# Projecting q and k in three tiles of three heads, with the additive one carried in spare rows

**Profiler page.** How to read it: one execution, slowest core, us unless ns; L and a number is a source line. 1 busy time by engine, 2 the same in 40 slices (tenths; PEclk the granted TensorE clock), 3 DMA queues, 4 the chain that set the end, 5 groups by cost and what they waited for, 6 DMA issues and landing times.

```text
span 284.6 us, 11661 instructions
## 1 busy us (share of the span) xinstructions
PE 255.6 (90%) x4106; PEld 192.0 (67%) x4107; DVE 224.4 (79%) x732; ACT 172.1 (60%) x464; POOL 163.2 (57%) x201
## 2 busy tenths in 40 slices
PE   7289979999999999999999998898687999999970
PEld 3154546576676666766767766687576999999960
DVE  6937697998899898999998999597974676666650
ACT  2036547666576676676676665656965676667730
POOL 3940505415459478388383383976989964554551
PEclk9759999999999999999999999999999999999996
DMA  6801000591712704503103021614464344444310
GB/s 182 234 0 40 2 2 2 152 271 38 210 48 82 220 3 132 170 14 87 59 31 126 2 89 69 182 46 132 140 204 150 100 145 129 113 121 130 110 31 0
DMA packets 21568, 28.46 MB, mean 100 GB/s; under 512 B 3327, under 2 KB 16515, under 8 KB 21520
## 3 DMA queue, kind: packets, MB, share of 16 engines
q1 hardware_dynamic: 17920, 19.26, 24.9%
q0 software_dynamic: 3296, 8.41, 8.2%
q10 hardware_dynamic: 304, 0.13, 0.2%
HBM read 15.38 MB, written 10.64 MB: 91 GB/s over the span
## 4 chain that ended last, share of the span: by engine, by line
PE 60%; DVE 10%; POOL 6%; issue 5%; DMA 3%; SPq 1%; ACT 1%; POOLq 1%; DVEq 0%
PE ps L864 15%; PE ps L940 9%; PE ps L968 9%; PE ps L878 6%; PE ps L828 4%; DVE phi L1233 4%; PE ps L868 4%; PE ps L892 3%; PE ps L900 2%; PE ps L907 2%; POOL sorted_rows L510 2%; PE ps L919 2%; DMA rin<-sorted_rows 2%; PE ps L934 2%; DMA sorted_rows<-rec,pos 1%
## 5 line engine op out<-in xcount | busy, mean ns | idle before, releaser
L624 ACT ACTIVATE ebuf<-ps 128x512 f32<-128x512 f32 x128 | 69.5, 595 | 39.1 <-PE ps L868 38.2
L1233 DVE SCALAR_TENSOR_TENSOR phi<-ebuf,ps 128x512 f32<-128x512 f32 x128 | 81.4, 677 | 12.1 <-ACT ebuf L624 11.2
L864 PE MATMUL ps<-qk,proj_w 64*128 64x512 f32 x384 | 62.1, 428 | 3.0 <-DVE phi L1233 2.7
L687 ACT ACTIVATE gT<-ps,b_cols 128x128 f32<-128x128 f32 x156 | 44.6, 368 | 17.0 <-PE ps L940 13.9
L968 PE MATMUL ps<-w_sb,gT 128*128 x312 | 42.2, 278 | 4.2 <-DVE y L1526 2.8
L968 PEld LDWEIGHTS ps<-w_sb,gT 128*128 128x128 f32 x312 | 37.9, 192 | 6.1 <-issue 5.9
L575 POOL DMA_INDIRECT out<-yo,tok x27 | 27.2, 1007 | 23.5 <-DVE yo L1542 22.3
L864 PEld LDWEIGHTS ps<-qk,proj_w 64*128 64x128 f32 x384 | 31.1, 185 | 13.5 <-issue 3.7
L510 POOL DMA_INDIRECT sorted_rows<-rec,pos x32 | 32.8, 1024 | 8.5 <-issue 7.5
L878 PEld LDWEIGHTS ps<-phi 128*32 128x32 f32 x2048 | 22.2, 112 | 20.9 <-issue 11.8
L878 PE MATMUL ps<-phi 128*32 128x32 f32 x2048 | 29.4, 199 | 0.0
(11 more groups left out here) (204 smaller groups left out, 455.1 us busy)
## 6 DMA issues: line engine op xcount, KB each, us to landing
rin<-sorted_rows SPq DMA_DIRECT2D x39, 192.5 KB, 2.5
vbd<-vals SPq DMA_DIRECT2D x32, 68.0 KB
w1b<-in_L_ffn_w SPq DMA_DIRECT2D x4, 512.0 KB, 4.1
w_sb<-in_L_ffn_w SPq DMA_DIRECT2D x8, 256.0 KB, 4.4
sorted_rows<-pad_rec SPq DMA_DIRECT2D x9, 192.5 KB, 6.0
x_all<-in_L_attn_x SPq DMA_DIRECT2D x2, 256.0 KB, 4.2
w1b<-in_L_ffn_b SPq DMA_DIRECT2D x1, 512.0 KB, 5.6
sorted_rows<-rec,pos POOLq DMA_INDIRECT x32, 3.3
```

The costliest lines, as they stand in the source:

```text
L624: nc.scalar.activation(ebuf[:, h % 2, j, :], x_ps[h % 2][:, j, :], ACT.Exp, scale=1.0 / SHRINK, bias=math.log(SHRINK) - 1.0).then_inc(s_ex ...
L687: last = nc.scalar.activation(gT[:, b, c_, :], h_ps[b][:, j, i * P:(i + 1) * P], ACT.Gelu, bias=b1_cols[:, bass.ds(e * FC + c_, 1)])
L864: mm(x_ps[h % 2][:, j, :], proj_w[rows, w_part, j, h % HH, :], qk_of(g, part, j)[rows, :], start=w_part < part, stop=False)
L1233: last = v.scalar_tensor_tensor(out=phi[:, h % 4, j, :], in0=ebuf[:, h % 2, j, :], scalar=SHRINK, in1=x_ps[h % 2][:, j, :], op0=ALU.min, o ...
```

**Starting point.**

| | before |
|---|---|
| median of 3 runs | 287.41 us (286.74 to 288.19) |
| profiled execution, its span | 286.61 us, 284.6 us |
| TensorE matmul busy | 255.6 us (90%) |
| VectorE busy | 224.4 us (79%) |
| ScalarE busy | 172.1 us (60%) |
| GpSimd busy | 163.2 us (57%) |
| chain of waits: TensorE, VectorE | 60%, 10% |

**Reference program.**

```python
h = _layernorm(x) * (1 + ca) + sa
qkv = h @ w_qkv.T                      # q, k, v: 8 heads x 16
qp = elu(einsum('bhcsd,hdf->bhcsf', q, proj)) + 1.0     # proj: 8 x 16 x 128
kp = elu(einsum('bhcsd,hdf->bhcsf', k, proj)) + 1.0
kv = einsum('bhcsf,bhcsd->bhcfd', kp, v)                # blocks of 32 tokens
out = einsum('bhcsf,bhcfd->bhcsd', qp, kv) / (einsum('bhcsf,bhcf->bhcs', qp, kp.sum(3)) + 1e-08)
x = x + ga * (out @ w_out.T + b_out)
```

**Patch.** q and k are no longer projected as one tile each of 128 rows, but in three tiles that hold three heads of q in rows 0 to 47 and the same heads of k in rows 64 to 111. Rows 48 to 63 and 112 to 127 come out of the product as zeros, and `keep_hi` writes ones into them with its bias. The low part of `proj_w` has 2^-40/16 in those rows, so that the product with it adds the one; the fourth pair of products is gone. ScalarE now builds `proj_w` by six scaled copies, and GpSimd makes only the remainder. On GpSimd the tables and that remainder stand ahead of the first norm's inverse root. The first group's third tile and its values follow the first head, and the next group's turns in group 0 stand one head later.

```diff
 # TensorE
             def feats(g, h):
-                if h == 0:
-                    pe.wait_ge(s_lo, 2 * g + 2)
+                if h % HT == 0:
+                    pe.wait_ge(s_lo, QT * g + h // HT + 1)
...
-                at = (h // HH * ROWS, (1 - h // HH) * ROWS)
                 for w_part, part in ((0, 1), (1, 0), (0, 0)):
                     for j in range(2):
-                        rows = slice(at[j], at[j] + ROWS)
-                        mm(x_ps[h % 2][:, j, :], proj_w[rows, w_part, j, h % HH, :], qk_of(g, part, j)[rows, :],
-                           start=w_part < part, stop=False)
-                for j in range(2):
-                    rows = slice(at[j], at[j] + ROWS)
-                    last = mm(x_ps[h % 2][:, j, :], unit[rows, :], unit[rows, 0:1].broadcast_to([ROWS, GT]), start=False, stop=True)
+                        rows = slice(ROWS * j, ROWS * (j + 1))
+                        last = mm(x_ps[h % 2][:, j, :], proj_w[rows, w_part, h, :], qk_of(g, part, h // HT)[rows, :],
+                                  start=w_part < part, stop=w_part == part)
...
+                late = 1 if g == 0 else 0
                 for h in range(H):
                     feats(g, h)
-                    if h == 0 and nxt:
+                    if h == 0 and g == 0:
+                        values(0)
+                        project(0, 2)
+                    if h == late and nxt:
                         turn_xn(g + 1)
-                    if h == 1 and nxt:
-                        project(g + 1, 0)
-                    if h == 4 and nxt:
-                        project(g + 1, 1)
+                    if h in (1 + late, 3 + late, 5 + late) and nxt:
+                        project(g + 1, (h - 1) // 2)
...
             turn_xn(0)
+            keep_busy(2, m_ps)
             project(0, 0)
             project(0, 1)
-            values(0)
 # ScalarE
+            def place_proj(part, from_):
+                for m in range(HT):
+                    n = (H - m + HT - 1) // HT
+                    nc.scalar.activation(proj_w[:, part, m:m + HT * (n - 1) + 1:HT, :], from_[:, 0:n, :], ACT.Identity,
+                                         scale=slot_mask[:, m:m + 1], bias=ones_w[:, 0:1] if part else 0.0).then_inc(set_proj, 1)
...
-                nc.scalar.copy(qk_of(g, 0, j), from_ps).then_inc(s_hi, 1)
+                nc.scalar.activation(qk_of(g, 0, i), qk_ps(g, i), ACT.Identity, bias=slot_mask[:, HT:HT + 1]).then_inc(s_hi, 1)
 # GpSimd
-            def make_proj():
...
-                g_.tensor_tensor(proj_own[:, :, :, :], proj_raw[:, :, :].unsqueeze(2).broadcast_to([P, 2, HH, FEAT]),
...
-                g_.tensor_copy(proj_w[:, 0, :, :, :], proj_own[:, :, :, :]).then_inc(set_own, 1)
...
-                g_.tensor_tensor(proj_w[:, 1, :, :, :], proj_own[:, :, :, :], proj_w[:, 0, :, :, :].bitcast(F32),
-                                 ALU.subtract).then_inc(set_proj, 1)
-
+            def split_proj():
+                pool.wait_ge(set_own, 1)
+                g_.tensor_tensor(proj_lo, proj_raw, proj_hi[:, :, :].bitcast(F32), ALU.subtract).then_inc(set_own, 1)
+
+            make_tables()
+            split_proj()
             norm1_inverse(0)
-            make_proj()
-            make_tables()
             norm1_apply(1)
 # VectorE, in the loop over the heads
+                late = 1 if g == 0 else 0
...
+                    if h == 0 and g == 0:
+                        split_lo(0, 2)
+                    if h in (2 + late, 4 + late, 6 + late) and nxt:
+                        split_lo(g + 1, (h - 2) // 2)
...
-                        if nxt:
-                            split_lo(g + 1, 0)
...
-                    if h == 5 and nxt:
-                        split_lo(g + 1, 1)
```

More of the change, by code:

```diff
@@ L64, in adaln_kernel @@
     ROWS = P // 2
+    HT = ROWS // HD - 1
+    QT = (H + HT - 1) // HT
     assert D == P and FEAT == P and H * HD == P and HH == NC and 2 * HD == BLK
@@ L81, in adaln_kernel @@
         x_all = sb("x_all", [P, NT, D])
[L82 to L89, removed]
+        setup = sb("setup", [P, F + D])
+        wqkv_sb = setup[:, 0:3 * D].rearrange("p (j d) -> p j d", j=3)
+        wo_sb = setup[:, 3 * D:4 * D]
+        wo_perm = setup[:, 4 * D:5 * D]
+        slot_mask = sb("slot_mask", [P, HT + 1])
+        ones_w = sb("ones_w", [P, 1])
+        proj_hi = sb("proj_hi", [P, QT, FEAT], F32R)
+        proj_w = sb("proj_w", [P, 2, H, FEAT], F32R)
+        wqkT = sb("wqkT", [P, QT, P])
         wvT = sb("wvT", [P, P])
-        wo_sb = sb("wo_sb", [P, P])
-        wo_perm = sb("wo_perm", [P, P])
         woT = sb("woT", [P, P])
@@ L129, in adaln_kernel @@
         hT = sb("hT", [P, GT])
-        qk = sb("qk", [P, 2, 2, 2, GT], F32R)
+        qk = sb("qk", [P, 2, 2, QT, GT], F32R)
         vals = sb("vals", [P, TG, H, VW])
@@ L215, in adaln_kernel @@
         rin = sb("rin", [P, RING, R])
+        rows_in = rin[:, :, :].rearrange("p b r -> p (b r)")
+        proj_raw = rows_in[:, 0:QT * FEAT].rearrange("p (i f) -> p i f", i=QT)
+        proj_lo = rows_in[:, QT * FEAT:2 * QT * FEAT].rearrange("p (i f) -> p i f", i=QT)
         sT = sb("sT", [P, 2, P])
@@ L219, in adaln_kernel @@
         w_slot = [spent[:, b * (F + D):(b + 1) * (F + D)] for b in range(4)]
-        w_slot.append(stage[:, 0:F + D])
+        w_slot.append(setup[:, :])
         w_slot.append(wmod_sb[:, 0:F + D])
@@ L246, in adaln_kernel, with qk_of, qk_ps @@
         o_ps_last = ps[:, 7, 0:TG * NC * VW]
-        k_first = ps[:, 4, :]
-        def qk_of(g, part, j):
-            return qk[:, bass.ds(g % 2, 1), part, j, :].rearrange("p a n -> p (a n)")
+        def qk_of(g, part, i):
+            return qk[:, bass.ds(g % 2, 1), part, i, :].rearrange("p a n -> p (a n)")
+        def qk_ps(g, i):
+            return ps[:, 4 + 2 * (i - 1), :] if isinstance(g, int) and g == 0 and i > 0 else t_ps
         def o_of(g, half):
@@ L259, in adaln_kernel @@
         l_exp = sem("l_exp")
-        c_ident = sem("c_ident"); c_ones = sem("c_ones"); c_unit = sem("c_unit"); c_half = sem("c_half"); c_vbd = sem("c_vbd"); c_iota = sem("c_iota"); c_before = sem("c_before"); c_tri = sem("c_tri"); c_dve = sem("c_dve"); c_exp = sem("c_exp"); set_silu = sem("set_silu")
+        c_ident = sem("c_ident"); c_ones = sem("c_ones"); c_raw = sem("c_raw"); c_half = sem("c_half"); c_vbd = sem("c_vbd"); c_iota = sem("c_iota"); c_before = sem("c_before"); c_tri = sem("c_tri"); c_dve = sem("c_dve"); c_exp = sem("c_exp"); set_silu = sem("set_silu")
         p_w = sem("p_w"); p_cols = sem("p_cols"); p_rows = sem("p_rows"); p_turn = sem("p_turn"); p_gate = sem("p_gate")
@@ L284, in _ @@
             sp.dma_start(x_all[:, 0:TG, :], xt[:, 0:TG, :]).then_inc(l_x0, 16)
-            sp.dma_start(wqkv_sb[:, :, :], w_qkv.rearrange("(j r) d -> r j d", j=3)).then_inc(l_attn, 16)
+            sp.dma_start(wqkv_sb, w_qkv.rearrange("(j r) d -> r j d", j=3)).then_inc(l_attn, 16)
             sp.dma_start(cT[:, :], c_cols).then_inc(l_c, 16)
@@ L288, in _ @@
             sp.dma_start(x_all[:, TG:2 * TG, :], xt[:, TG:2 * TG, :]).then_inc(l_x1, 16)
-            sp.dma_start(wo_sb[:, :], w_out).then_inc(l_gate, 16)
+            sp.dma_start(wo_sb, w_out).then_inc(l_gate, 16)
             sp.dma_start(bout_bc[:, :], b_out.rearrange("(a d) -> a d", a=1).partition_broadcast(P)).then_inc(l_gate, 16)
@@ L370, in _ @@
             g_ = nc.gpsimd
+            g_.memset(proj_raw, 0.0).then_inc(c_raw, 1)
             g_.memset(ident[:, :], 0.0).then_inc(c_ident, 1)
@@ L376, in _ @@
                              base=0, pattern=[[-1, P]], channel_multiplier=1).then_inc(c_ident, 1)
-            g_.memset(unit[:, :].bitcast(F32), math.sqrt(SHRINK / ROWS)).then_inc(c_unit, 1)
+            g_.memset(wqkT[:, :, :], 0.0).then_inc(c_raw, 1)
             def make_tables():
@@ L432, in norm1_apply @@
                                  ALU.mult).then_inc(s_xn, 1)
-            def make_proj():
-                pool.wait_ge(l_proj, 48)
-                pool.wait_ge(c_half, 1)
-                g_.tensor_tensor(proj_own[:, :, :, :], proj_raw[:, :, :].unsqueeze(2).broadcast_to([P, 2, HH, FEAT]),
-                                 head_mask[:, :].unsqueeze(1).unsqueeze(3).broadcast_to([P, 2, HH, FEAT]), ALU.mult).then_inc(set_own, 1)
+            def split_proj():
                 pool.wait_ge(set_own, 1)
-                g_.tensor_copy(proj_w[:, 0, :, :, :], proj_own[:, :, :, :]).then_inc(set_own, 1)
-                pool.wait_ge(set_own, 2)
-                g_.tensor_tensor(proj_w[:, 1, :, :, :], proj_own[:, :, :, :], proj_w[:, 0, :, :, :].bitcast(F32),
-                                 ALU.subtract).then_inc(set_proj, 1)
+                g_.tensor_tensor(proj_lo, proj_raw, proj_hi[:, :, :].bitcast(F32), ALU.subtract).then_inc(set_own, 1)
+            make_tables()
+            split_proj()
             norm1_inverse(0)
-            make_proj()
-            make_tables()
             norm1_apply(1)
@@ L611, in _ @@
```

(92 more changed lines are left out.)

**Predicted.** TensorE set the pace before, and VectorE was to become the bound in the groups. 3 us over seven groups plus 2 us left from the set-up made 5 us, so 282.4 us, range 278.5 to 286 us.

**Effect.** The kernel now needs 5.3% more time.

The kernel became slower. The changed kernel takes 302.88 us (median of 4 runs, 302.10 to 303.81) against 287.80 us (median of 4, 286.74 to 288.65): a ratio of 1.053, 95% interval 1.048 to 1.058. The prediction was 282.4 us, with 278.5 to 286 us as its range.

A forecast was written before the change was run, and what follows sets the result against it.

The forecast's parts named there:

- a group becomes 0.4 us shorter: Groups of heads: VectorE becomes the bound, a group loses at most about 0.8 us, 0.4 us expected, 3 us over seven groups.
- the strongest way to the other side: Seven groups: later remainders hold TensorE about 1 us each, set-up keeps nothing, third remainder costs 0.68 us; near 290 us; slower 0.07.
- the next group's values wait there for a remainder behind head 7: Group 0, head 7: the next group's values wait for a remainder VectorE makes only after its own head 7.
- half of the 4 us which the set-up gains goes back: Group 0: about half the first head's earlier start is lost again, the values and third tile now inside; about 2 us left.
- 3.0 us a group off TensorE: Each group: removing 8 pairs of products of ones takes 12.1 us / 4 = 3.0 us off TensorE.
- 1.9 us: TensorE per group: 3.0 us off for the ones, about 1.1 us added by a third projection, some 1.9 us less.
- The first head was forecast near 16 us: Set-up: the first head, at 20.46 us before, should start near 16 us, needing one tile only.
- the norm started 2.2 us later than before, not 1 us: Set-up: the first norm was to start 1 us later, behind the weights' remainder, and take under 2 us.
- the warm-up products ahead of them: Set-up: the two projections, 3.78 us at a low clock, get warm-up products ahead; no separate gain given.
- the slow first norm: Set-up: the norm took 5.70 us for four small operations while GpSimd copied head-wise weights; those copies go to ScalarE.
- so little slack: VectorE in the groups: only about 1.5 us idle a group, against a third remainder of 0.68 us.
- the 2 us that the forecast left of the set-up's gain: Set-up and group 0 together: about 2 us left after about half the first head's earlier start goes back.

**Why the prediction was wrong.**

**The main cause.** The projected q and k are held as a high part and a rounding remainder. VectorE makes the remainder of each projected tile behind the features of the head at hand, and TensorE, which takes its products in program order, stands at the next projection or at the values until the one shared PSUM bank has been read. In the changed kernel these waits are 22.5 us (14.7 us at the projections, 7.8 us at the values). With nothing changed but the remainder's place, ahead of the features instead of behind them, they fall to about 1 us and the kernel from 302.88 to 280.07 us. With the move in group 0 alone it takes 294.02 us. So the placement costs 22.81 us: 8.86 us in group 0 and 13.95 us in the later groups. That is more than the whole loss; without it the change makes the kernel faster, 280.07 us against 287.13 us. (The two series differ by 0.7 us in the kernel before, 287.80 and 287.13 us, so the differences are good to about that.)

**The step that failed** is that a group becomes 0.4 us shorter because VectorE becomes the bound and fills its idle time; it became about 2.0 us longer. The prediction added up what each engine has to do and left out of its sum that with a third tile every group has three hand-overs, closer together, at which TensorE waits for VectorE. The mechanism was in the prediction, as the strongest way to the other side, with "about 1 us in each of seven groups" and 290 us, and the chance of slower was set at 0.07. Its own terms do not give 290 us: 1 us and a third remainder of 0.68 us in each of seven groups are 11.8 us on top of 287.4 us, and the prediction does not say what it sets against them. Measured were 2.2 to 2.6 us of TensorE's waits in a steady group (0.26, 1.40 and 0.79 us in the one from 140 to 156 us), and about 2.0 us on the group's length: from the first head of group 1 to the copy of the last group's values six groups took 21.6 us each instead of 19.6 us. Both engines end up idle: from 120 to 150 us TensorE for 4.1 us in place of none, VectorE for 4.0 us in place of 2.5.

**Group 0.** The prediction said that the next group's values wait there for a remainder behind head 7, and that half of the 4 us which the set-up gains goes back. The place was right, the size wrong: that wait is 3.26 us, and two more of 2.87 and 1.42 us stand at the projections, where the remainder sits behind other set-up work (once behind VectorE's own 1.78 us wait for GpSimd). With the low clock after them, group 0 grew by 10.6 us, not 2. With the remainder moved ahead in group 0 alone, 9.0 us of that were gone.

**The ones.** The prediction took 3.0 us a group off TensorE for the products of constant tiles that had added the one, and that was mis-sized. With these products left out of the kernel before, TensorE's busy time fell by 11.8 us, 1.5 us a group, half of what their row adds up to: their time overlapped that of other matmuls. From one head's first product to the next group of products the kernel before took 1.11 us (71.57 to 72.68 us), the changed kernel 0.90 us (52.97 to 53.87 us): 0.21 us a head, or 1.7 us a group, close to the 1.5 us. The Trainium skill, in "Trainium Kernel Development and Optimization", section Performance Expectations, calls matmul busy time a bad metric for the distance to roofline, because matmuls are pipelined. The traces here show the same of the price of one group of products: 24.2 us in its row, 11.8 us in what its removal took off. Beside the third projection little is left for TensorE: with the remainder moved ahead everywhere it is busy 250.3 us, 5.3 us or 0.7 us a group less than before, where the prediction had 1.9 us.

**What held.** The first head was forecast near 16 us and started at 16.18 us. Its parts were less exact: the norm started 2.2 us later than before, not 1 us, and the two projections still took 3.38 us, at a granted clock of 0.58 where it had been 0.50, so the warm-up products ahead of them bought little. The prediction put the slow first norm down to GpSimd's copies of the head-wise weights beside it; with these gone, and GpSimd idle beside it, the norm took 1.11 us instead of 5.70 us. The Trainium skill, in "Trainium Architecture — The Big Picture", section What this means for kernel authors, says that VectorE and GpSimd share a port pair under an exclusive lock; the two times agree with that, though no run moved these copies alone. VectorE did have so little slack that it sets the pace once TensorE is not held: with the remainder moved ahead it is busy 77.97 of 80 us and a group takes 19.0 us, 0.6 us less than before (0.4 us was forecast). There the first head of group 1 starts 2.0 us earlier than before (40.54 against 42.54 us), the 2 us that the forecast left of the set-up's gain, and the 280.07 us lie near the forecast of 282.4 us. So the forecast fits a kernel with the change's work and another place for the remainder.

**What stays open.** Why the third projection of a group waits 1.40 us and the second 0.26 us, with the same distance in heads, was not tested. The load of VectorE is hardly the reason: it stood idle for 1.12 us ahead of the features that hold that remainder up, waiting for exponentials. ScalarE had just waited 1.51 us for TensorE's block products (0.39 us in the turn before) and then made the tile's high part, 0.69 us, ahead of those exponentials; no run moved that high part. With the second projection of the kernel before moved one head earlier, two heads behind the first, the kernel took 289.91 us, only 0.8% more, so the distance alone is not the cost.

**What to carry to other kernels.**

When a change adds a step to a chain that passes between two in-order engines through one buffer, look first at what stands ahead of each hand-over in the receiving engine's order; the sum of the work says nothing about it. A short operation that another engine waits for belongs ahead of a long one that nobody waits for yet: here 0.68 us of work placed behind 1.29 us, and behind the wait for that longer operation's own inputs, made 22.8 us of 302.88 us. Size a matmul by the distance from start to start of what surrounds it, not by its busy time.

**What the runs showed of the hardware.**

TensorE's clock fell after waits of a few microseconds in group 0, and the work behind them took longer: after an idle stretch from 29 to 32 us (0.13 us of work) the granted clock was 0.59 over the next 3 us, and it was 0.50, the 1.2 GHz level, from 47 to 52 us, after a stretch of 4 us with 0.74 us of work. At the lower clock the values' products took 2.07 us instead of 1.16 us. With the remainder moved in group 0 alone the clock stayed at 1.00 through these stretches. The move does not always keep it: with every remainder moved the clock was 0.58 from 39 to 43 us, after 4 us with 2.56 us of work, and in the kernel before without the products of ones it was 0.61 from 39 to 43 us and 0.53 from 43 to 47 us, after 4 us with 2.70 us of work. The kernel before had 2.70 us of work from 39 to 43 us and stayed at 1.00. In the steady groups, with waits of 0.2 to 1.6 us, the clock was 1.00 throughout from 60 to 180 us.
